# Down products ahead of the begun gate and up products in each step of a fused MoE and recurrence kernel

**Profiler page.** How to read it: one execution, slowest core, us unless ns; L and a number is a source line. 1 busy time by engine, 2 the same in 40 slices (tenths; PEclk the granted TensorE clock), 3 DMA queues, 4 the chain that set the end, 5 groups by cost and what they waited for, 6 DMA issues and landing times.

```text
span 929.2 us, 35091 instructions
## 1 busy us (share of the span) xinstructions
PE 884.6 (95%) x11640; PEld 736.7 (79%) x11640; DVE 785.3 (85%) x4962; ACT 537.5 (58%) x2919; POOL 242.5 (26%) x630
## 2 busy tenths in 40 slices
PE   5789999999999999999999999999999999799998
PEld 4667888888888787888888887878888888688787
DVE  4677888899998999899999999999989998788655
ACT  5334656566666666575656666665756565555433
POOL 4222124132322232231423232322323131210201
PEclk9889999999999999999999999999999999689899
DMA  8100000000000000000000000000000000000000
GB/s 229 32 4 2 6 2 4 4 3 2 9 2 8 3 7 3 2 9 2 9 2 9 2 9 3 8 2 5 6 3 8 3 6 2 5 2 3 7 2 7
DMA packets 12580, 10.13 MB, mean 11 GB/s; under 512 B 2064, under 2 KB 11632, under 8 KB 12400
## 3 DMA queue, kind: packets, MB, share of 16 engines
q1 hardware_dynamic: 12400, 7.89, 3.1%
HBM read 6.84 MB, written 1.05 MB: 8 GB/s over the span
## 4 chain that ended last, share of the span: by engine, by line
PE 83%; DVE 8%; issue 4%; ACT 2%; POOL 1%; DMA 0%; DVEq 0%; SPq 0%; ACTq 0%
PE gu L1204 33%; PE dn L1228 23%; PE zb L1250 22%; DVE hist L1071 5%; ACT feed L835 2%; PE zb L1130 1%; PE zb L1151 1%; DVE feed L1102 1%; PE zb L1133 1%; PE zb L1124 1%; DVE hidden L1022 1%; PE zb L1166 0%; DVE y L944 0%; PE zb L1161 0%; POOL rt_exps_a L682 0%
## 5 line engine op out<-in xcount | busy, mean ns | idle before, releaser
L835 ACT ACTIVATE feed<-zb 128x4 f32<-128x4 f32 x2048 | 286.3, 177 | 317.8 <-PE zb L1250 294.3
L1204 PE MATMUL gu<-xs,w_hi 128*128 128x256 f16 (+3 forms) x2052 | 422.2, 272 | 5.8 <-DVE w_lo L1013 4.0
L1071 DVE TENSOR_TENSOR_SCAN hist<-coef,feed 128x24 f16<-128x24 f32 x2048 | 321.1, 195 | 70.5 <-ACT feed L835 36.7
L1250 PEld LDWEIGHTS zb<-hist,wh_hi 128*128 128x128 f16 x4096 | 257.0, 96 | 145.0 <-DVE hist L1071 91.1
L1250 PE MATMUL zb<-hist,wh_hi 128*128 128x2 f16 x4096 | 342.8, 170 | 22.8 <-DVE hist L1071 18.8
L1228 PE MATMUL dn<-wd,hidden 128*128 128x128 f32 x1890 | 353.3, 288 | 0.2
L1204 PE MATMUL gu<-xs,w_lo 128*128 128x256 f16 (+3 forms) x1026 | 275.9, 271 | 0.0
L1250 PE MATMUL zb<-hist,wh_lo 128*128 128x2 f16 x2048 | 273.7, 164 | 0.0
L1228 PEld LDWEIGHTS dn<-wd,hidden 128*128 128x128 f32 x1890 | 269.9, 192 | 3.3 <-DVE hidden L1022 0.6
L1022 DVE SCALAR_TENSOR_TENSOR hidden<-gu,silu 128x128 f32<-128x128 f32 (+1 forms) x864 | 238.1, 276 | 20.6 <-ACT silu L841 15.0
L1102 DVE TENSOR_TENSOR feed<-hist 128x16 f32<-128x16 f16 (+1 forms) x1067 | 187.7, 176 | 30.4 <-DVE hist L1071 4.1
(11 more groups left out here) (130 smaller groups left out, 663.5 us busy)
## 6 DMA issues: line engine op xcount, KB each, us to landing
w<-expert_gate SPq DMA_DIRECT2D x3, 352.0 KB, 6.2
w<-expert_up SPq DMA_DIRECT2D x3, 352.0 KB, 7.1
x<-x SPq DMA_DIRECT2D x32, 32.0 KB, 2.1
wd<-expert_down SPq DMA_DIRECT2D x4, 256.0 KB, 6.4
out<-acc_b SPq DMA_DIRECT2D x32, 32.0 KB, 1.8
wd<-expert_down SPq DMA_DIRECT2D x2, 192.0 KB, 7.4
w<-expert_gate SPq DMA_DIRECT2D x2, 176.0 KB, 6.8
w<-expert_up SPq DMA_DIRECT2D x2, 176.0 KB, 6.4
```

The source lines that it names most:

```text
L835: act.activation(c_slots, z.unsqueeze(2).to_broadcast([P, SEQS, 2]), ACT.Tanh, scale=1.0 / Z_SCALE).then_inc(c_ready[l], 1)
L1071: dve.tensor_tensor_scan(out=hist[:, place(g, l):place(g, l) + STATE], data0=at_step(coef[l][d % 2], t), data1=feed[g % 2][:, l].rearrange ...
L1204: mm = pe.matmul(dst, part[g][:, r], src[:, low, c], start=(g == 0 and p == 0), stop=(p == last), skip_group_check=True)
L1250: mm = pe.matmul(z, wh16[w][:, l, :], hist[:, place(g - 1, l) + slot:place(g - 1, l) + STATE:SLOTS], start=False, stop=(n == 2), skip_grou ...
```

**Timings so far.**

| | before |
|---|---|
| median time | 931.47 us |
| profiled execution | 931.0 us, span 929.2 us |
| TensorE matmul busy | 884.6 us (95%) |
| VectorE busy | 785.3 us (85%) |
| ScalarE busy | 537.5 us (58%) |
| chain that ended last | PE 83%, DVE 8%, issue 4%, ACT 2% |
| of it by line | gu L1204 33%, dn L1228 23%, zb L1250 22%, hist L1071 5% |
| granted TensorE clock | 0.976 |

**Task.**

```python
def _ffn(x, gw, uw, dw):
    return jax.nn.silu(x @ gw.T) * (x @ uw.T) @ dw.T
# mixture: one shared _ffn for every token, plus 8 experts (hidden size 352) weighted by the top 2 of a softmax
def step(h, uv_t):                       # per layer and time step
    u_t, v_t = uv_t
    gate = jax.nn.sigmoid(u_t)
    cand = jnp.tanh(v_t + h @ W_h.T + b_h)
    h_new = gate * cand + (1.0 - gate) * h
    y = h_new @ W_out.T + b_out
    return (h_new, y)
x = x + 0.5 * mixture(_layernorm(x))
x = x + recurrence(_layernorm(x))        # two layers, 1024 steps each
x = x + 0.5 * mixture(_layernorm(x))
```

**Change tried.** The loop over the down products moves ahead of the loop over the passes of begun chunks. The plan, the steps in which things lie and the order on the other engines stay as they are.

```diff
                             mm.then_inc(z_ready[l], 1)
+                    for h in "ab":
+                        for j, w, on in jobs_at(win, k, down_at[h]):
+                            down(win, on, w, j, h)
                     for j, w, on, branch, passes, begun in products_at(win, k):
                         if begun:
                             gate_or_up(win, on, w, j, branch, passes)
-                    for h in "ab":
-                        for j, w, on in jobs_at(win, k, down_at[h]):
-                            down(win, on, w, j, h)
                     for j, w, on, branch, passes, begun in products_at(win, k):
                         if not begun:
                             gate_or_up(win, on, w, j, branch, passes)
```

**Outcome.** Run time went up by 6.0%.

The new order takes 986.75 us (986.0 to 987.12) against 931.0 us (930.41 to 931.99) for the old one in the same series: ratio 1.0599, 95% interval 1.0586 to 1.0611, 55.8 us slower. The granted TensorE clock is 0.974 against 0.976, so the clock has no part in it.

What follows compares the result with a forecast made beforehand. Two close limits were taken: the recurrent loop (about 0.74 us) and TensorE's work of a full step (about 0.75 us). About 380 delayed silus at 0.14 us gave 53 us more, so 985 us, range 948 to 1020.

Steps and rivals of the forecast that it cites:

- the last link of its path: On ScalarE behind the late silu: the next tanh, working in order, starts late and delays the recurrent loop by some 0.3 us.
- The begun pass starts 0.45 us later, the silu ends late: On TensorE at a chunk's last pass: four downs ahead shift it 0.45 us, silu ends near 504.3 instead of 503.84.
- As ScalarE works in order, the next tanh and the ring are late: On ScalarE behind the silu: tanh and recurrent loop late by some 0.3 us with four downs, about 0.1 with two.
- the ring: The recurrent loop of six small products, tanh and scan, said to return in about 0.74 us.
- the forecast's way: From late silu to late next tanh on in-order ScalarE, then the recurrent loop; some 0.3 us with four downs.
- About 380 silus are delayed, 0.14 us each: Of 513 silus, about 380 delayed, from three chunks of four in the stretch read; 380 x 0.14 = 53 us.
- Some 0.08 us where downs stand directly behind the recurrent products: On TensorE: four downs take 0.53 us there against 0.45 behind a pass, some 0.08 us in a full step.
- Half of it hidden behind steps that are late anyway through VectorE: Half the delay per silu would vanish in steps VectorE already makes late, leaving 0.14 us each.
- The way to no loss, with earlier downs freeing buffers: Tanh late by less than VectorE's lag, buffers freed sooner: about 929 us; chances 0.04 for faster, 0.06 for the same.

**Why the prediction came out right in size, and where it was wrong.**

The forecast was 985 us (948 to 1020), slower; measured were 986.75. The main cause is the one it named: the last pass of a chunk now stands behind the down products, and its silu starts late. With the silu made late alone, TensorE's order untouched, the kernel took 964.2 us against 930.3: 34 of the 56 us. The rest comes from the down products, which take longer directly behind the recurrent products. That the forecast came within 2 us is luck: a count too high and a price too low cancelled, and the last link of its path was not the one that ended last.

- **"The begun pass starts 0.45 us later, the silu ends late": right.** Four down instructions took 0.53 us from start to start and stood ahead of the pass. The silu's idle wait for TensorE rose from 44.2 to 128.1 us.
- **"As ScalarE works in order, the next tanh and the ring are late": the step that failed.** The tanh is late, but it does not end last. VectorE is in order too, and its program has the chunk's first multiply ahead of the next scans. The multiply waits for the silu directly: its wait rose from 15.0 to 56.7 us, the scan's wait for the tanh only from 36.7 to 42.7. From 150 to 800 us the chain that ended last goes through 101 silus, before the change through none, and behind each of the 101 come the multiply and the scan, never the tanh. The Trainium skill (TensorE: Matmul & The Clock Gate, section "Architectural detail: the array is 16× 32×32, not 1× 128×128") says that ScalarE's and VectorE's queues are strict first in, first out. The trace agrees: VectorE idled 0.38 us at a multiply with the scans behind it. Yet the tanh is close behind. At the 101 places the scan starts 0.17 us (median) after its tanh ended, and a scan that waits for the tanh alone starts 0.03 us after it, so the multiply adds some 0.14 us to what the tanh alone would have cost. With the multiplies moved half a step later, which alone costs 34.8 us, the new order took 992.0 us against 964.0 for the old, and the scan's wait for the tanh was what grew (60.6 to 93.7 us). So the forecast's way is real and comes second.
- **"About 380 silus are delayed, 0.14 us each": the count too high, the price too low.** Three of four chunks in one short stretch were taken for the whole. The plan has 271 such chunks. With the downs first in the steps of these 271 alone the kernel took 981.3 us, 51.0 more than before and so 0.19 us each, of which the late silu alone is 33.9 / 271 = 0.125. So 380 x 0.14 = 53 us hit the total with a count 40% too high and a price a quarter too low.
- **"Some 0.08 us where downs stand directly behind the recurrent products": right per step, too small in the sum.** The downs' busy time rose by 0.074 to 0.078 us for each changed step, and there are 471 of them, also where no silu waits. What of it reached the end was measured apart: 6.2 us from the 200 steps in which no chunk ends (downs first there alone: 936.5 us), and 17.1 us from the 271 in which one does (downs first there alone: 981.3 us, against 964.2 with the same silus waiting for the same work in the old order). That is 23 us, some two fifths of the loss.
- **"Half of it hidden behind steps that are late anyway through VectorE": about so in number, its reason open.** Of the 271 late silus 135 lie on the chain that ended last and 136 do not. Whether VectorE's own lag hid those was not tested. Where the delay was not hidden, VectorE was the engine through which it travelled. Of the dearer downs, 9 of 15 us were hidden in the steps where no chunk ends.
- **The way to no loss, with earlier downs freeing buffers, did not come.** TensorE idled for the scans more and not less: the weight loads of the recurrent products waited 131.6 us for them against 91.1. What the earlier downs may have saved was not measured apart.

**What to carry to other kernels.**

Within a step of fixed work, put first what other engines wait for, and last what nobody waits for soon; here the other way round cost 6%. Ask of a late producer who stands in every queue behind its consumers, on each in-order engine, and read from the chain which of these ways ends last. Count the places where a change bites from the program's own plan, and not from a short stretch. Look at what stands directly behind tiny products: here an f32 product there cost 0.08 us more than behind a long pass, and an f16 pass did not.

**What the runs showed of the hardware.**

What an f32 product costs depends on what goes ahead of it. Four down instructions took 0.45 us behind a gate or up pass of 256 columns and 0.53 us behind recurrent products of 2 columns; for two of them, the medians over the whole kernel before are 0.22 and 0.30 us. The extra busy time of the downs is nearly the same for each changed step in three kernels (15.0 us over 200 steps, 20.1 over 271, 36.9 over 471). The whole difference is in the first of them: its distance to the next start is 0.19 us (median) behind recurrent products and 0.11 behind a pass, and the weight load of a down instruction lasts 0.19 us. That this load stands unhidden there fits these numbers; no run changed it alone. The gate and up passes, with f16 weights, showed no such price in the same place: directly behind recurrent products one costs 0.11 us (median of 820 in the kernel before), as the pass that starts at 503.15 in its timeline does.

A "busy" TensorE hid the loss: its busy time rose by 41 us (884.6 to 925.9) for the same 11640 matmuls. This is not the downs' 37 us, as the rows of a page overlap. With the silu late alone TensorE's busy time rose by 21.5 us (to 906.1), while the downs' row stayed at 353.4; with downs first only where no chunk ends it rose by 5.6 us (to 890.2), while the downs' row rose by 15.0.
